# New half-tile slots beside the scans, and one of two channel blocks convolved on VectorE

### What does this kernel compute?

```python
xz = x @ in_proj_w.T + in_proj_b            # 512 columns
x_main, z = jnp.split(xz, 2, axis=-1)       # 256 channels each
xc = causal depthwise conv of x_main over 4 taps of the sequence, + conv_b
xc = silu(xc)
ssm = xc @ x_proj_w.T + x_proj_b            # B, C (16 each), delta
h_t = exp(A * dt_t) * h_(t-1) + dt_t * B_t * xc_t;  y_t = sum_n h_t * C_t + D * xc_t
r = (y * silu(z)) @ out_proj_w.T + ...      # then LayerNorms and the FP4 feed-forward
```

### What does the change do?

For the second channel block (m = 1) of the six halves that the main loop prepares (f = 2 to 7), the four folded products and the small one are replaced: TensorE does one in_proj product, ScalarE drains it with its bias to a new buffer `x_in`, VectorE multiplies and adds the four taps, and ScalarE applies Silu with the convolution's bias to their sum. A transpose and two VectorE instructions are added to the setup. Besides, the slots of most other work on all four engines are new; they now stand in four tables. `down` is cut into four calls, `ssm_by_channel` into two, and the Ln of the softplus gets a slot of its own.

```diff
+        TE_AT = dict(x1qT=1, down=(0, 0, 0, 0), gate_up=(2, 3, 6, 8), bias=5, residual=9, turn=6, rows=(8, 8), ssm=10,
+                     out_proj=(9, 12), x_tok=(13, 15), xT=16, conv0=(18, 18, 19, 20), in_x=22, z=(27, 28),
+                     hqT=(26, 30), down_res=31, sums_from=11, sums_lag=5)
+        AC_AT = dict(x_in=23, x1qT=2, gate_up=(2, 5, 7, 9), y=(5, 5), out=7, rows=10, silu_z=10, silu_gate=10, ssm=12,
+                     ln=13, x_tok=(13, 15), xT=16, conv=22, step_h=21, x1=22, order_dt=25, silu_conv=27, z=(27, 30),
+                     step_x1=27, hqT=(29, 30), by_token=(2, 10, 17, 24), save=(15, 21, 30))
+        VE_AT = dict(taps=(23, 24, 25, 26), stats_out=0, mom_out=1, skip=6, gate=7, stats_r=12, mom_r=12,
+                     amax_h=(11, 15), centre=13, sum_s=15, stats_s=17, inv_h=18, mom_s=19, scaled_h=(18, 18),
+                     add_h=(20, 23), round_h=(22, 24), amax_x1=23, scaled_x1=26, add_x1=28, round_x1=29)
+        GP_AT = dict(select=(1, 2, 9, 12), out=1, xb=4, hidden=(4, 4), rstd_r=5, scale_h=7, softplus=9, rstd_s=9,
+                     scale_x1=11, back_h=(10, 13), back_x1=14)
...
+            def drain_x_in(f):
+                act.wait_ge(conv_filled, BLKS * f + 2)
+                if f > 2:
+                    act.wait_ge(taps_added, TAPS * (f - 2))
+                at = (f % 2) * HALF + TAPS - 1
+                A.activation(x_in[:, at:at + HALF], f_ps[:, :], ACT.Identity, bias=columns[:, 1:2]).then_inc(x_in_ready, 1)
+
             def silu_conv(f):
-                act.wait_ge(conv_filled, BLKS * f + 2)
-                A.activation(xc[:, f % XC_RING, 1, :], f_ps[:, :], ACT.Silu, bias=conv_bias[:, 1:2]).then_inc(xc_ready, 1)
                 act.wait_ge(conv_drained, f - 1)
                 A.activation(xc[:, f % XC_RING, 0, :], xc[:, f % XC_RING, 0, :], ACT.Silu).then_inc(xc_ready, 1)
+                act.wait_ge(taps_added, TAPS * (f - 1))
+                A.activation(xc[:, f % XC_RING, 1, :], xc[:, f % XC_RING, 1, :], ACT.Silu, bias=columns[:, 5:6])\
+                    .then_inc(xc_ready, 1)
...
+            def add_tap(f, tap):
+
+                at = (f % 2) * HALF + tap
+                x, w, to = x_in[:, at:at + HALF], conv_taps[:, 1, tap:tap + 1], xc[:, f % XC_RING, 1, :]
+                if tap == 0:
+                    dve.wait_ge(x_in_ready, f - 1)
+                    V.tensor_scalar(to, x, w, None, ALU.mult).then_inc(taps_added, 1)
+                else:
+                    dve.wait_ge(taps_added, TAPS * (f - 2) + tap)
+                    V.scalar_tensor_tensor(to, x, w, to, ALU.mult, ALU.add).then_inc(taps_added, 1)
...
+            def in_proj_x(f):
+
+                pe.wait_ge(conv_drained, f - 1)
+                at = (f % 2) * HALF + TAPS - 1
+                T.matmul(f_ps[:, :], in_wT[:, :], xT[:, at:at + HALF], start=True, stop=True).then_inc(conv_filled, 1)
...
-                    if early is not None and 17 <= u < 21:
-                        conv(early, 0, u - 17)
-                    if early is not None and 22 <= u < 26:
-                        conv(early, 1, u - 22)
...
+                    for tap in range(TAPS):
+                        if early is not None and u == TE_AT["conv0"][tap]:
+                            conv(early, 0, tap)
+                    if early is not None and u == TE_AT["in_x"]:
+                        in_proj_x(early)
```

More of the change, by code:

```diff
@@ L562, in _ @@
                 for k in range(N):
-                    if g is not None and k in (1, 4, 9):
-                        select_B(g, (1, 4, 9).index(k) + 1)
-                    if e3 is not None and k == 2:
+                    if g is not None and k in GP_AT["select"][0:3]:
+                        select_B(g, GP_AT["select"].index(k) + 1)
+                    if e3 is not None and k == GP_AT["out"]:
                         rsqrt(e3, 2)
-                    if e is not None and k == 3:
+                    if e is not None and k == GP_AT["xb"]:
                         x_plus_beta(e)
-                    if e2 is not None and k in (5, 6):
-                        silu_times_up(e2, k - 5)
-                    if e is not None and k == 7:
+                    for i in range(2):
+                        if e2 is not None and k == GP_AT["hidden"][i]:
+                            silu_times_up(e2, i)
+                    if e is not None and k == GP_AT["rstd_r"]:
                         rsqrt(e, 0)
-                    if e2 is not None and k == 8:
+                    if e2 is not None and k == GP_AT["scale_h"]:
                         scale_of_h(e2)
-                    if f is not None and k == 8:
+                    if f is not None and k == GP_AT["softplus"]:
                         softplus(f)
-                    if e is not None and k == 10:
+                    if e is not None and k == GP_AT["rstd_s"]:
                         rsqrt(e, 1)
-                    if e is not None and k == 12:
+                    if e is not None and k == GP_AT["scale_x1"]:
                         scale_of_x1(e)
-                    if e2 is not None and k in (12, 13):
-                        scale_back_h(e2, k - 12)
-                    if f is not None and k == 14:
+                    for i in range(2):
+                        if e2 is not None and k == GP_AT["back_h"][i]:
+                            scale_back_h(e2, i)
+                    if f is not None and k == GP_AT["select"][3]:
                         select_B(f, 0)
-                    if e is not None and k == 15:
+                    if e is not None and k == GP_AT["back_x1"]:
                         scale_back_x1(e)
@@ L801, in _ @@
                 for u in range(SLOTS):
-                    k, m = u // 2, u % 2
-                    ahead = tile_at(s, k + DA_AHEAD)
+                    ahead = tile_at(s, u // 2 + DA_AHEAD)
                     if ahead is not None:
[L805 to L808, removed]
+                        exp_dA(ahead, u % 2)
+                    for q in range(GROUPS):
+                        if g is not None and 0 <= u - AC_AT["by_token"][q] < CH:
+                            dbx_by_token(g, q, u - AC_AT["by_token"][q])
+                    if e2 is not None and u == AC_AT["x1qT"]:
                         drain_x1qT(e2)
@@ L814, in _ @@
                         drain_z(1, u - 13)
[L815 to L819, removed]
+                    if e2 is not None and u in AC_AT["gate_up"]:
+                        drain_gate_up(e2, AC_AT["gate_up"].index(u))
+                    for b in range(2):
+                        if e is not None and u == AC_AT["y"][b]:
+                            drain_y(e, b)
+                    if e3 is not None and u == AC_AT["out"]:
                         normalise_out(e3)
-                    if f is not None and u == (11 if s == 1 else 9):
+                    if f is not None and u == (11 if s == 1 else AC_AT["rows"]):
                         drain_rows(f)
-                    if s > 1 and u == 10 and (f is not None or e2 is not None):
+                    if f is not None and u == (13 if s == 1 else AC_AT["ssm"]):
+                        drain_ssm(f)
+                    if s > 1 and u == AC_AT["silu_z"]:
                         if s == 2:
@@ L827, in _ @@
                             silu_z(f)
[L828 to L831, removed]
+                    if e2 is not None and u == AC_AT["silu_gate"]:
+                        silu_gate(e2)
+                    if f is not None and u == (13 if s == 1 else AC_AT["ln"]):
+                        log_ssm(f)
                     if s == 1 and u == 15:
@@ L834, in _ @@
                         drain_x_tok(1, 1)
-                    if s > 1 and f is not None and u in (13, 15):
-                        drain_x_tok(f, (u - 13) // 2)
-                    if early is not None and u == 16:
+                    for i in range(2):
+                        if s > 1 and f is not None and u == AC_AT["x_tok"][i]:
+                            drain_x_tok(f, i)
+                    if early is not None and u == (max(16, AC_AT["xT"]) if s == 1 else AC_AT["xT"]):
                         drain_xT(early)
-                    if early is not None and u == 21:
+                    if early is not None and u == AC_AT["conv"]:
@@ L840, in _ @@
                         drain_conv(early)
-                    if e2 is not None and u == 21:
+                    if early is not None and u == AC_AT["x_in"]:
+                        drain_x_in(early)
+                    if e2 is not None and u == AC_AT["step_h"]:
                         step_of_h(e2)
-                    if e is not None and u == 23:
+                    if e is not None and u == AC_AT["x1"]:
                         normalise_x1(e)
-                    if f is not None and u == 25:
+                    if f is not None and u == AC_AT["order_dt"]:
@@ L846, in _ @@
                         order_dt(f)
-                    if early is not None and u == 26:
```

(161 more changed lines are left out.)

26 lines of the change are left out of this document (19 added, 7 removed).

### What does the profiler show before the change?

The page is one execution under the profiler, slowest core; times in us unless marked ns, Lnnn a source line. Parts: engine busy times, 40 slices in busy tenths (PEclk is TensorE's granted clock), DMA queues, the critical chain, the costliest instruction groups (busy, mean ns, idle before and its releaser), DMA issues.

```text
span 640.1 us, 10511 instructions
## 1 busy us (share of the span) xinstructions
PE 569.0 (89%) x3888; PEld 464.5 (73%) x3888; DVE 478.9 (75%) x719; ACT 437.9 (68%) x780; POOL 474.5 (74%) x362
## 2 busy tenths in 40 slices
PE   6899998999989999899989999999987898788164
PEld 3468786877687888779687887879786788676143
DVE  3499879677669967896759867896769858993823
ACT  2587776967696959686786959686795658444242
POOL 1266978787879977888778977888788977995433
PEclk9899999999999999899989999899989999999697
DMA  3501312231123112131113113131203112000000
GB/s 95 214 18 70 99 67 75 93 84 66 67 85 100 67 67 101 29 138 67 62 41 100 66 67 102 34 116 67 83 19 83 67 67 100 0 2 18 0 16 17
DMA packets 21857, 43.63 MB, mean 68 GB/s; under 512 B 2882, under 2 KB 16686, under 8 KB 17710
## 3 DMA queue, kind: packets, MB, share of 16 engines
q1 hardware_dynamic: 21806, 42.96, 20.2%
HBM read 40.58 MB, written 2.37 MB: 67 GB/s over the span
## 4 chain that ended last, share of the span: by engine, by line
PE 64%; ACT 12%; DVE 10%; POOL 6%; issue 6%; DMA 1%; SPq 0%; DVEq 0%; POOLq 0%; ACTq 0%
PE dbx_ps L1403 19%; PE y_ps L1422 12%; PE f_ps L1317 8%; PE gr_ps L1472 4%; DVE hs L1028 4%; PE dbx_ps L1401 4%; POOL hc L501 3%; PE f_ps L1502 3%; ACT L713 2%; ACT dA L713 2%; PE f_ps L1363 2%; ACT L687 1%; PE gr_ps L1440 1%; PE f_ps L1352 1%; ACT L666 1%
## 5 line engine op out<-in xcount | busy, mean ns | idle before, releaser
L501 POOL TENSOR_TENSOR hc<-hs,C_rep 128x1024 f32<-128x1024 f32 x128 | 303.9, 2375 | 91.2 <-DVE hs L1028 54.5
L1403 PEld LDWEIGHTS dbx_ps<-sel_B,x_tok 128*128 128x128 f32 x1536 | 190.9, 192 | 57.4 <-issue 28.8
L1403 PE MATMUL dbx_ps<-sel_B,x_tok 128*128 128x128 f32 x1536 | 208.3, 279 | 14.0 <-DVE hs L1028 13.4
L1028 DVE TENSOR_TENSOR_SCAN hs<-dA,h_last,dbx_ps 128x512 f32<-128x512 f32 x128 | 161.9, 1272 | 54.2 <-PE dbx_ps L1403 38.0
L1028 DVE TENSOR_TENSOR_SCAN hs<-dA,dbx_ps 128x512 f32<-128x512 f32 x128 | 154.3, 1213 | 53.4 <-PE dbx_ps L1403 37.1
L713 ACT ACTIVATE dA<-dt_rep,A_neg 128x512 f32<-128x512 f32 x256 | 177.1, 716 | 17.6 <-DVE hs L1028 13.6
L1422 PE MATMUL y_ps<-ident,hc 128*128 128x128 f32 x1024 | 149.3, 277 | 0.1
L1422 PEld LDWEIGHTS y_ps<-ident,hc 128*128 128x128 f32 x1024 | 121.9, 144 | 1.2 <-issue 0.7
L725 ACT ACTIVATE dbx_tok<-x_tok,Bdt_tok 128x256 f32<-128x256 f32 x128 | 63.4, 497 | 0.0
L1317 PE MATMUL f_ps<-xT,conv_wT 128*128 128x512 f32 x112 | 57.5, 600 | 0.0
L1401 PE MATMUL dbx_ps<-ident,dbx_tok 128*128 128x128 f32 x256 | 40.6, 283 | 15.3 <-ACT dbx_tok L725 12.4
(11 more groups left out here) (241 smaller groups left out, 773.8 us busy)
## 6 DMA issues: line engine op xcount, KB each, us to landing
C_rep<-C_dram SPq DMA_DIRECT2D x32, 1024.0 KB, 4.8
x_front<-in_L_attn_x_dram SPq DMA_DIRECT2D x8, 256.0 KB, 2.8
x_epi<-in_L_attn_x_dram SPq DMA_DIRECT2D x8, 256.0 KB, 2.8
dt_raw<-dt_dram SPq DMA_DIRECT2D x7, 256.0 KB, 5.6
out_dram<-out_sb SPq DMA_DIRECT2D x7, 256.0 KB, 2.3
hs<-in_L_attn_in_proj_w_dram SPq DMA_DIRECT2D x1, 256.0 KB, 2.7
C_dram<-ssm_rows SPq DMA_DIRECT2D x8, 32.0 KB, 3.9
out_dram<-out_sb SPq DMA_DIRECT2D x2, 128.0 KB, 1.8
```

Source lines behind the costliest of these rows:

```text
L501: G.tensor_tensor(hc[:, j % HC_RING, :, :], hs[:, j % H_RING, :].rearrange("p (m t) -> p m t", m=BLKS), C_rep[:, at:at + 1, :].broadcast_t ...
L1028: V.tensor_tensor_scan(h, dA[:, j % DA_RING, m, :], dbx_ps[:, m, :], first, ALU.mult, ALU.add)\
L1403: last = T.matmul(dbx_ps[:, m, c * P:(c + 1) * P], x_tok[:, g % 2, c, m * P:(m + 1) * P], sel_B[:, j // GROUP % SEL_RING, n % GROUP * CH + ...
```

### How fast was the old version?

| what | value |
|---|---|
| median of 3 runs | 642.32 us (642.25 to 643.14) |
| the profiled execution's own time | 641.83 us |
| its span | 640.1 us |
| TensorE busy | 569.0 us (89%) |
| VectorE busy | 478.9 us (75%) |
| ScalarE busy | 437.9 us (68%) |
| GpSimd busy | 474.5 us (74%) |
| the chain that ended last, by engine | PE 64%, ACT 12%, DVE 10%, POOL 6%, issue 6% |

### Did it help?

Run time went down by 2.8%.

The kernel takes 624.19 us after the change (median of 4 runs, 623.59 to 624.4), beside 642.29 us before: 18.1 us less, ratio 0.9719 with a 95% interval of 0.970 to 0.9738.

The account below looks back on a forecast made before the run. TensorE was taken to set the pace: 2.9 us less a step, 17.3 us in six steps, would give 625 us. VectorE's loss leaves about 12 us, new waits take 2 us: likeliest 632 us, range 623 to 641 us.

Parts of the forecast that it names:

- some 12 us from the convolution: In six steps preparing a later half: about 2 us a step left of TensorE's saving after VectorE's loss, or 12 us.
- 2.9 us less a step: TensorE, convolution stretch: four products and the small one (3.75 us) give way to one of 0.86 us; 17.3 us in six steps.
- VectorE's counterclaim: Same stretch: four taps add at most 2.8 us a step to nearly full VectorE; some 1 us a step lost.
- The 688 ns: VectorE's taps on 128x512: each priced at 688 ns from a like instruction, at most 2.8 us a step for four.
- The gap that the prediction named and passed over: 398 to 408 us, TensorE waiting for ScalarE: the later Ln may give a little back, or the new slots take more.
- The last two steps and the tail gain nothing: End of the kernel: these prepare no half, so no gain was expected there.
- The strongest way to a slower time: VectorE's fullest slots: taps hold up scans, a step loses 0.7 us more than 2.9 us saved; 646 us, chance of slower 0.16.

### Why the prediction came near, and for the wrong reason

The forecast was 632 us, 623 to 641 us; the time is 624.19 us, beside 642.29 us before. The direction and the range held, the account did not: that the time fell into the range is luck. The prediction had some 12 us from the convolution and next to nothing from the new slots. **The main cause of the 18.1 us is the new slots, not the convolution: with the new slots and the four folded products kept on TensorE the kernel took 618.3 us, 24 us less than before; with the second block's convolution moved to VectorE in the old slots it took 662.3 us, 20 us more.** In the new slots the exchange of the four products for one product and the taps costs 5.9 us.

**The step that failed first: "2.9 us less a step", on the path.** TensorE was busy 10.00 of 10 us where the convolution stands, VectorE 9.66 to 9.72. From this the prediction took TensorE's 2.9 us a step as the gain and some 1 us as VectorE's counterclaim, which left 2 us a step. None of it arrived, although TensorE was busy 2.1 us a step less. With the new slots, steps 3 to 6 of the main loop (a step is the scans of one half) are 0.3 to 0.7 us longer with the single product and the taps than with the four products, and the first two are 2.1 and 1.7 us longer. TensorE's spared time became waits, over the whole kernel: for the scans 16.8 us in place of 8.5, for GpSimd's products 11.7 in place of 5.0, for the drain of z 2.7 in place of 0.5. What the prediction left out is GpSimd, busy 8.3 to 9.1 of 10 us in the same stretch before. With three of the four taps cut to 4 of 512 columns the kernel took 615.4 us, only 2.9 us less than with the four products, and in steps 3 to 6 TensorE still stood 1.6 to 1.7 us a step for GpSimd's products, a wait of at most 0.2 us a step with the four products. So VectorE alone does not account for the lost saving; what would come of sparing GpSimd as well was not tried.

**The taps were priced by the wrong instruction.** The 688 ns came from an instruction that reads one tensor in SBUF and one in PSUM; a tap reads two in SBUF. The second to fourth taps measured 852 ns in the middle and 2299 ns at most in the kernel after, and 1330 ns in the middle in the old slots. With the second input moved to PSUM (which leaves the sum of the taps out, at the same width) all of them took 715 to 720 ns, and the kernel 619.45 us: 4.7 of the 5.9 us that the exchange costs come from this one property. The Trainium skill has the rule ("SBUF — State Buffer", section "SBUF: two separate sides"): VectorE, in an instruction with two SBUF inputs, and a GpSimd instruction that reads SBUF take a shared port pair as an exclusive lock for a whole instruction, and the other is blocked. The traces agree in the main: taps of 4 columns took 0.19 us five times and up to 1.78 us thirteen times, each of these ending within 0.02 us of a GpSimd instruction. Four of the short ones overlapped a GpSimd instruction of 0.34 us on 32 columns and were not held up.

**The gap that the prediction named and passed over was a large source.** It read 7.80 of 10 us busy at a clock of 0.83 in one stretch, where TensorE waits for ScalarE, and allowed "a little" for it. The chain of before at the same gap one step earlier, in the fifth step:

```profile
325.72 1.28 ACT L687
327.00 0.01 issue
327.02 0.03 ACT sp_log L687
327.05 0.19 issue
327.24 1.28 ACT L713
328.52 0.01 issue
328.54 0.72 ACT dA L713
329.26 0.41 ACT dbx_tok L725
...
329.80 0.63 PE dbx_ps L1401 x4
330.43 1.51 PE y_ps L1422 x8
331.94 0.85 PE f_ps L1382 x4
332.79 0.85 PE dbx_ps L1401 x4
333.64 1.07 PE y_ps L1422 x8
```

ScalarE loads the table of Ln, computes 0.2 us, loads the table of Exp again (1.28 us each), and only then makes the fourth dbx_tok (a piece of dt·B·x by token, which TensorE places in PSUM), for which TensorE has stood still 2.2 us. Behind that TensorE runs part of the stretch at the lower of its two clock levels, 1.2 in place of 2.4 GHz: the granted clock is 0.83 over these 10 us. Eight sums (y_ps) take 1.51 and 1.07 us, four transposes 0.85 us. The same work with the new slots and the four products:

```profile
318.39 0.87 PE y_ps L1480 x8
319.26 0.44 PE f_ps L1440 x4
319.70 0.44 PE dbx_ps L1459 x4
320.13 0.87 PE y_ps L1480 x8
```

The excess behind the wait is (1.51 - 0.87) + (0.85 - 0.44) + (0.85 - 0.44) + (1.07 - 0.87) = 1.66 us. Wait and slow clock are 2.2 + 1.7 = 3.9 us, an estimate from these rows; the fifth step of the kernel with the new slots alone is 4.0 us shorter than before. That is not shown to be Ln's place alone, which was tried both ways. Moved alone in the kernel before, Ln brought 7.1 us, 1.9 us of it in the fifth step, and put TensorE behind the copies of x_tok (8.6 us of waits in place of 12.4). Put back alone in the kernel with the new slots, it cost 11.2 us, 1.7 us of it in the fifth step. So Ln's place is worth 7 to 11 of the 24 us of the new slots; the other moved slots bring the rest. Part of what they do can be seen: the wait for x_tok that came up when Ln alone was moved does not appear with the new slots. On what a switch costs, the Trainium skill ("ScalarE: Activation LUTs", section "What ACT_TABLE_LOAD costs") has 1283 ns for the load, which the rows here show, and 2.66 us in all with a drain. The chain above shows no drain: 0.01 us lie between the load and the next instruction, so here the measurement decides for 1.28 us.

**"The last two steps and the tail gain nothing" was wrong.** The seventh and eighth prepare no half and became 2.7 and 5.7 us shorter, 8.4 of the 18.1 us. The new slots alone show the same eighth step, 61.1 us in place of 66.8, and putting Ln back leaves it there (61.3 us). In that step TensorE waited 8.2 us for scans and 1.5 us for GpSimd's y_tok before, and 3.0 us for scans and 1.7 us for GpSimd's products after. Which of the moved slots does that was not isolated. The tail did gain nothing (64.9 us from the last scan on before, 65.7 after).

**The strongest way to a slower time was the right mechanism, undersized.** Drain, four dependent taps and Silu in VectorE's fullest slots, scans held up behind them, 646 us: in the old slots the convolution moved in this way took 662.3 us, with TensorE's waits for scans at 38.1 us in place of 13.4. The whole change escaped it with the new slots. Which of them did it, the earlier VectorE work or the closed gap behind ScalarE, was not tried apart.

### What carries over to other kernels?

When a change has two halves, run each alone before crediting either: here one brought 24 us and the other cost 6 to 20, and the sum looked like the saving of the half that lost. Where an engine is busy 10 of 10 us in one stretch, look first at the stretches in which it waits or its clock falls: here the place of one instruction that stood between two table loads was worth 7 to 11 us of the kernel, and 2.9 us a step of matrix products taken off TensorE, with two other engines nearly as full, were worth nothing. Price a VectorE instruction by one with the same operand places, and try it with only one SBUF tensor where GpSimd is busy beside it.

### What was not expected of the hardware?

- A VectorE instruction on 128x4 elements with two tensors in SBUF took 0.19 to 1.78 us, by what GpSimd was doing. It goes both ways: in the second to sixth step GpSimd's select among full taps took 2.01 us and its products up to 2.79 us; with one input of the taps in PSUM the selects of these steps took at most 1.57 us and the products at most 2.55 us.
- TensorE's clock: in the fifth step of before, the stretch of 10 us with TensorE's wait of 2.2 us shows a granted clock of 0.83; in the kernel with the new slots, the four products and Ln put back, the stretch in which TensorE is idle 1.7 us at the same place shows 1.00.
